# A graph layer behind a layer norm: halves contiguous in DRAM, moments spread out, inversion in five operations

**Profile.** The page is one execution under the profiler, slowest core; times in us unless marked ns, Lnnn a source line. Parts: engine busy times, 40 slices in busy tenths (PEclk is TensorE's granted clock), DMA queues, the critical chain, the costliest instruction groups (busy, mean ns, idle before and its releaser), DMA issues.

```text
span 744.6 us, 8423 instructions
## 1 busy us (share of the span) xinstructions
PE 735.9 (99%) x3249; PEld 604.1 (81%) x3249; DVE 653.0 (88%) x524; ACT 564.4 (76%) x449; POOL 9.0 (1%) x21
## 2 busy tenths in 40 slices
PE   7999999999999999999999999999999999999998
PEld 5777888888888888888888888888888888888886
DVE  5999999999999999988888888888888888888875
ACT  6877787888778888877877677787777777777773
POOL 0000000000000000000000000000000000000000
PEclk9999999999999999999999999999999999999999
DMA  8999999999999999999999999999999999999990
GB/s 323 421 421 382 405 381 418 380 412 408 382 417 374 419 399 391 377 396 382 419 379 396 370 361 384 376 393 383 364 391 388 364 387 365 382 389 373 381 376 26
DMA packets 42855, 281.69 MB, mean 378 GB/s; under 512 B 4992, under 2 KB 5504, under 8 KB 10304
## 3 DMA queue, kind: packets, MB, share of 16 engines
q1 hardware_dynamic: 41616, 277.24, 95.0%
q0 software_dynamic: 1200, 3.93, 1.3%
HBM read 276.96 MB, written 4.19 MB: 378 GB/s over the span
## 4 chain that ended last, share of the span: by engine, by line
PE 92%; DVE 3%; DMA 3%; ACT 1%; issue 0%; SPq 0%; DVEq 0%; ACTq 0%
PE bank L437 30%; PE bank L428 29%; PE bank L431 29%; DMA raw<-adj_in 3%; DVE a_lo L309 2%; PE bank L448 1%; ACT a_hi L218 1%; PE bank L470 0%; PE bank L454 0%; PE bank L471 0%; PE bank L469 0%; PE bank L455 0%; PE bank L453 0%; ACT a_hi L212 0%; ACT h L226 0%
## 5 line engine op out<-in xcount | busy, mean ns | idle before, releaser
L309 DVE TENSOR_TENSOR a_lo<-raw,a_hi 128x2048 fp32r<-128x2048 f32 x254 | 579.7, 2288 | 74.5 <-PE bank L437 62.6
L218 ACT CAST a_hi<-raw 128x2048 fp32r<-128x2048 f32 x254 | 484.8, 1915 | 153.8 <-PE bank L437 137.9
L437 PE MATMUL bank<-a_lo,h_hi 128*128 128x512 f32 x1020 | 273.8, 390 | 1.2 <-DVE a_lo L309 1.1
L428 PE MATMUL bank<-a_hi,h_hi 128*128 128x512 f32 x1016 | 273.5, 391 | 1.1 <-ACT a_hi L218 1.0
L431 PE MATMUL bank<-a_hi,h_lo 128*128 128x512 f32 x1016 | 271.7, 389 | 0.0
L437 PEld LDWEIGHTS bank<-a_lo,h_hi 128*128 128x128 f32 x1020 | 190.8, 188 | 43.8 <-DVE a_lo L309 4.3
L431 PEld LDWEIGHTS bank<-a_hi,h_lo 128*128 128x128 f32 x1016 | 190.8, 188 | 40.0
L428 PEld LDWEIGHTS bank<-a_hi,h_hi 128*128 128x128 f32 x1016 | 189.3, 188 | 40.3 <-issue 1.9
L226 ACT ACTIVATE h<-base,shift,rstd 128x128 f32<-128x128 f32 x128 | 52.9, 483 | 0.0
L323 DVE BATCH_NORM_STATS2 moments<-base 128x6 f32<-128x128 f32 x64 | 18.0, 286 | 2.9 <-DMA base<-x_in 2.9
L205 POOL DMA_DIRECT2D out<-strip_sb x15 | 8.3, 551 | 707.2 <-DVE strip_sb L372 707.2
(11 more groups left out here) (55 smaller groups left out, 103.2 us busy)
## 6 DMA issues: line engine op xcount, KB each, us to landing
raw<-adj_in SPq DMA_DIRECT2D x254, 1024.0 KB, 7.1
strip_sb<-x_t_in SPq DMA_DIRECT2D x16, 256.0 KB, 7.1
out<-strip_sb POOLq DMA_DIRECT2D x15, 256.0 KB, 6.7
base<-x_in SPq DMA_DIRECT2D x6, 512.0 KB, 8.5
raw<-adj_in SPq DMA_DIRECT2D x4, 512.0 KB, 7.5
base<-x_in SPq DMA_DIRECT2D x4, 256.0 KB, 8.5
out<-strip_sb SPq DMA_DIRECT2D x2, 128.0 KB, 1.8
w<-w_t_in SPq DMA_DIRECT2D x2, 64.0 KB, 6.1
```

Source lines behind the costliest of these rows:

```text
L218: nc.scalar.copy(a_hi[:, c % HI, :], raw[:, c % RAW, :]).then_inc(hi_ready, 1)
L309: nc.vector.tensor_tensor(a_lo[:, c % LO, :], raw[:, c % RAW, :], a_hi[:, c % HI, :].bitcast(F32), ALU.subtract).then_inc(lo_ready, 1)
L428: nc.tensor.matmul(bank[:], h_hi[:, tile, :], a_hi[:, c % HI, n * BANK:(n + 1) * BANK], start=first, stop=False)
L437: mm = nc.tensor.matmul(bank[:], h_hi[:, tile, :], a_lo[:, c % LO, n * BANK:(n + 1) * BANK], start=False, stop=last)
```

**Old kernel.**

| | before |
|---|---|
| median of 3 runs | 745.9 us (745.89 to 746.18) |
| profiled execution, its own time | 746.38 us |
| its span in the profile | 744.6 us |
| TensorE busy | 735.9 us, 99% of the span |
| VectorE busy | 653.0 us, 88% |
| ScalarE busy | 564.4 us, 76% |

**Reference program.**

```python
def _layernorm(x, axis=-1, eps=1e-05):
    m = jnp.mean(x, axis=axis, keepdims=True)
    v = jnp.var(x, axis=axis, keepdims=True)
    return (x - m) / jnp.sqrt(v + eps)

# x (8192, 128), adj (8192, 8192), W (128, 256), b (128), all float32
h = jnp.maximum(_layernorm(x, axis=-1), 0.0)
neigh = adj @ h
out = x + h @ W[:, :128].T + neigh @ W[:, 128:].T + b
```

**Modification.** Three things change. The host stores each of the first two chunks as two contiguous halves of 512 KB, and the loads follow; before, each half was 128 rows of 4 KB at a stride of 8 KB. The list of chunks behind which moments are gathered becomes one tile at a time, from tiles 4 to 23 at chunks 1 to 4, 9 to 12, 14, 15, 17, 18, 20 to 22 and 24 to 28, and the pieces of `x` are loaded ahead of chunks 3, 8, 13 and 18 in place of 2, 5, 9 and 13; with `GATHERED`, batches 1 to 4 are inverted behind splits 5, 13, 19 and 29 in place of 4, 10, 16 and 28. The correction of the reciprocal root takes one operation fewer: with `var_eps` four times as large, the root gives `y` of half the size, and `(3 - var_eps*y*y) * y` is the corrected value.

```diff
--- before.py
+++ after.py
@@ -45,13 +45,12 @@
 
 
 BATCHES = [(0, 4), (4, 8), (8, 12), (12, 16)] + [(a, a + 8) for a in range(16, TILES, 8)]
-GATHER = {1: (4, 5), 2: (5, 7), 3: (7, 8), 5: (8, 9), 6: (9, 10), 8: (10, 11), 9: (11, 12),
-          11: (12, 13), 12: (13, 14), 14: (14, 15), 15: (15, 16)}
-GATHER.update({17 + 3 * (n // 2) + n % 2: (16 + n, 17 + n) for n in range(8)})
+GATHER = {c: (t, t + 1) for t, c in enumerate((1, 2, 3, 4, 9, 10, 11, 12, 14, 15, 17, 18,
+                                               20, 21, 22, 24, 25, 26, 27, 28), 4)}
 for first in range(24, TILES, 8):
     GATHER.update({2 * first - 19 + 2 * n: (first + n, first + n + 1) for n in range(8)})
 GATHERED = {i: max(c for c, (a, b) in GATHER.items() if b <= BATCHES[i][1]) for i in range(1, len(BATCHES))}
-X_AT = {2: 1, 5: 2, 9: 3, 13: 4} | {2 * BATCHES[i][0] - 21: i for i in range(5, len(BATCHES))}
+X_AT = {3: 1, 8: 2, 13: 3, 18: 4} | {2 * BATCHES[i][0] - 21: i for i in range(5, len(BATCHES))}
 CONSTS_AT = 60
 
 HALVED = 2
@@ -174,7 +173,8 @@
             load_x(0)
             for n in range(2 * HALVED):
                 half = slice(n % 2 * CHUNK // 2, (n % 2 + 1) * CHUNK // 2)
-                sp.dma_start(raw[:, n // 2, half], adj[n // 2, :, half]).then_inc(half_loaded[n], 16)
+                place = adj[n // 2, n % 2 * P // 2:(n % 2 + 1) * P // 2, :].rearrange("a (b m) -> (a b) m", b=2)
+                sp.dma_start(raw[:, n // 2, half], place).then_inc(half_loaded[n], 16)
             for c in range(HALVED, CHUNKS):
                 if c in X_AT:
                     load_x(X_AT[c])
@@ -330,7 +330,7 @@
             def add_eps(i):
                 a, b = BATCHES[i]
                 dve.wait_ge(mean_var_ready, b)
-                nc.vector.tensor_scalar(var_eps[:, a:b], mean_var[:, a:b, 1], EPS, None, ALU.add).then_inc(var_ready, 1)
+                nc.vector.tensor_scalar(var_eps[:, a:b], mean_var[:, a:b, 1], EPS, 4.0, ALU.add, ALU.mult).then_inc(var_ready, 1)
 
             def invert(i):
 
@@ -338,15 +338,14 @@
                 v, y, s = var_eps[:, a:b], guess[:, a:b], scratch[:, a:b]
                 dve.wait_ge(std_ready, i + 1)
                 nc.vector.reciprocal(y, std[:, a:b]).then_inc(newton_step, 1)
-                dve.wait_ge(newton_step, 5 * i + 1)
+                dve.wait_ge(newton_step, 4 * i + 1)
                 nc.vector.tensor_tensor(s, v, y, ALU.mult).then_inc(newton_step, 1)
-                dve.wait_ge(newton_step, 5 * i + 2)
+                dve.wait_ge(newton_step, 4 * i + 2)
                 nc.vector.tensor_tensor(s, s, y, ALU.mult).then_inc(newton_step, 1)
-                dve.wait_ge(newton_step, 5 * i + 3)
-                nc.vector.tensor_scalar(s, s, -0.5, 1.5, ALU.mult, ALU.add).then_inc(newton_step, 1)
-                dve.wait_ge(newton_step, 5 * i + 4)
-                nc.vector.tensor_tensor(rstd[:, a:b], y, s, ALU.mult).then_inc(newton_step, 1)
-                dve.wait_ge(newton_step, 5 * i + 5)
+                dve.wait_ge(newton_step, 4 * i + 3)
+                nc.vector.scalar_tensor_tensor(out=rstd[:, a:b], in0=s, scalar=3.0, in1=y, op0=ALU.subtract,
+                                               op1=ALU.mult, reverse0=True).then_inc(newton_step, 1)
+                dve.wait_ge(newton_step, 4 * i + 4)
                 nc.vector.scalar_tensor_tensor(out=shift[:, a:b], in0=mean_var[:, a:b, 0], scalar=-1.0,
                                                in1=rstd[:, a:b], op0=ALU.mult, op1=ALU.mult).then_inc(norm_ready, 1)
 
@@ -553,6 +552,9 @@
     blocks = np.empty((CHUNKS, P, CHUNK), np.float32)
     for c, (t, e) in enumerate(ORDER):
         blocks[c] = adj[e * CHUNK:(e + 1) * CHUNK, t * P:(t + 1) * P].T
+    for c in range(HALVED):
+
+        blocks[c] = blocks[c].reshape(P, 2, CHUNK // 2).transpose(1, 0, 2).reshape(P, CHUNK)
     blocks[FIRST:] = (adj[wide:].reshape(GROUPS - WIDE, BANK, STRIP_CHUNKS, PER, P).transpose(0, 2, 4, 3, 1)
                       .reshape(CHUNKS - FIRST, P, CHUNK))
     arrays = {
```

**Estimate beforehand.** TensorE bounds the kernel after the start, VectorE until then. Savings against new waits summed to 1.7 us slower with the halves no faster, 0.2 us slower at full rate; about 1 us taken: 746.9 us, range 744.6 to 748.2.

**Effect.** New time over old: 1.0021, so close to no change.

| | before | after |
|---|---|---|
| median of 13 runs | 745.9 us (745.27 to 746.55) | 747.57 us (747.24 to 748.48) |
| ratio after to before | | 1.0021, 95% interval 1.0013 to 1.003 |
| span of the profiled execution | 744.6 us | 745.8 us |

A forecast was written before the change was run, and what follows sets the result against it.

The forecast's parts named there:

- Only what moves that last stall, or sets up a later one, moves the end.: After the start TensorE is full at 2.73 us per chunk; its last stall ends at 62.71 us, behind a VectorE split.
- The losses of TensorE: Late splits 7, 15 and 31 cost TensorE about 1.1 us at chunks 7 and 15, 1.4 at 31, 0.5 at 32.
- The lighter VectorE: Two gathered tiles and an inversion go behind split 17, two earlier inversions shorten by 0.2 us each: about 2.3 us less.
- the halves no faster: Case where contiguous halves of the first chunks do not speed up transfers: chunk 17 at 62.5 us, total 1.7 us slower.
- The halves at full rate: Contiguous halves lift 317 GB/s at 5 to 10 us to 419; transfers up to 2 us sooner, 1.5 for TensorE; even bet.
- The other side: Faster transfers, and VectorE far enough ahead at splits 13 and 29 that ScalarE's waits cost nothing: about 743.5 us; faster 0.13.

**Why the prediction was right.**

The forecast was about 1 us slower, 746.9 us, and the kernel took 747.57 us against 745.9: 1.7 us slower. The forecast held "within 0.2%" for likeliest (0.50) and gave "slower by over 0.2%" 0.37; the ratio, 1.0021 (1.0013 to 1.003), lies on the border of the two. The main cause was named by it and is shown by the runs. With one gather a chunk, batches 1, 2 and 4 are inverted on VectorE behind its splits 5, 13 and 29, one or more chunks later than before, just when ScalarE wants them behind its own splits 6, 14 and 30. ScalarE waited 3.6 us in three places. Its next cast came late each time, so VectorE idled for 1.97, 1.55 and 1.97 us before its splits 7, 15 and 31, and TensorE, which both feed, had no reserve: it lost 1.55, 1.17 and 1.57 us there. With `h` made one chunk later on ScalarE and all else as changed, the kernel took 742.74 us, 4.8 us less; with only these three inversions moved later in the kernel before, it took 748.99 us, 2.9 us more.

- "Only what moves that last stall, or sets up a later one, moves the end." This held to a tenth of a microsecond. The last stall of TensorE moved from chunk 17 (62.71 us) to chunk 32 (104.74 us); the end of chunk 32 came 1.17 us later, and the profiled span grew by 1.2 us. The new kernel was ahead by 2.04 us at chunk 6 and still by 0.86 us at chunk 30, and two losses of 1.57 and 0.46 us behind that more than used it up.
- The losses of TensorE were sized at 1.1 us at chunk 7, 1.1 at 15, 1.4 at 31 and 0.5 at 32, 4.1 us in all. They were 1.55, 1.17, 1.57 and 0.46 us, 4.75 in all, and there was one of 0.48 us at chunk 16, which the forecast doesn't name and where the kernel before lost 0.68. The places were right, the sum a little low.
- The lighter VectorE: gathers and an inversion moved behind chunk 17 and two inversions shortened. Chunk 17 ended 0.82 us sooner, against a forecast of 0.2 us with the halves no faster. The start was earlier than that case assumed: the cast of chunk 2 began at 12.70 us and not at 14.39, 1.7 us sooner in place of 0.6. How much of this is the change isn't shown, since two executions with the same loads differed by 0.7 us there. With the old lists of gathers, the shorter inversion and the contiguous halves together took 745.23 us beside 746.08, a difference whose interval reaches no gain at all.
- The halves at full rate: an even bet on up to 2 us in the transfers, 1.5 of them for TensorE. This was the poor term. Even by the two rates it named it was too large: what 317 GB/s moves in 5 us, 419 GB/s moves in 3.8, which is 1.2 us. The stretch from 5 to 10 us rose from 317 to 351 GB/s and not to 419, and a kernel with the old halves reached 370 there in another execution. With the halves alone the kernel took 745.4 us, 0.7 us less than before, with an interval that reaches no gain at all; the profile shows 0.3 us at the end.
- The size. With the halves no faster, the forecast's sum was 1.7 us slower, and that is the difference of the medians. That they agree so closely is in part luck: in the profiles the lead at chunk 17 was 0.6 us larger and the two losses behind it together 0.1 us larger than in this sum, so the spans differ by 1.2 us; the rest of the difference of the medians comes from the profiled execution of before, which was 0.5 us above its median.
- The other side, no cost of the new waits and 743.5 us, needed VectorE far enough ahead. It wasn't at any of the three: at chunk 31 the split came 1.97 us after VectorE was free. With the waits taken away by a later `h` the kernel went below that figure, to 742.74 us, and without the halves at full rate (355 GB/s from 5 to 10 us).

Left open: whether making `h` one chunk later would help the kernel before too, with its old lists, was not tried. In that kernel TensorE lost 0.02, 0.26, 0 and 0 us at chunks 7, 15, 31 and 32, and with the three inversions moved later 1.56, 1.36, 0.77 and 0.48, so the waits, and not the place of `h` alone, make most of the losses there. But the 4.8 us are what the later `h` gave the changed kernel, not the exact price of the waits nor a measure of the new lists' worth. The shorter inversion was not timed alone, and what the layout of the halves alone brings isn't settled either, beyond 0 to 1.3 us.

**What to carry to other kernels.**

When work is moved off a busy engine to the rate of use, look at who waits for its result in program order: an engine that works through its list in order can pay for a late small result with a late start of its next large operation. Write down behind which operation of the producer the result comes and behind which one of the consumer it is wanted, and leave time between the two; here, having ScalarE ask one chunk later was worth 4.8 us of 747.6. And sum gains and losses up to the last stall of the limiting engine: an early lead counts only by what the later stalls leave of it. Here 2.04 us at chunk 6 had become 0.86 at chunk 30, and stalls of 2.03 us followed.

**What was new about the hardware.**

The rate of the first 5 us of transfers was 200 to 215 GB/s in the four profiles with contiguous halves and 169 and 176 in the two with halves at a stride; from 5 to 10 us it was 337 to 355 against 317 and 370, which overlap. Either layout reached 419 to 431 GB/s from 10 to 15 us. So most of the slow start isn't explained by the stride; what does explain it stays open.

In the inversions, VectorE's operations on 128 x 4 floats took 0.16 to 0.17 us each and those on 128 x 8 floats 0.17, the reciprocal up to 0.20, and one followed another every 0.20 us or so: dropping one of six saves 0.2 us at either width. The Trainium skill's page "VectorE: DVE Perf Modes", section "The TRN2 errata — SBUF-src ops pay a fixed extra latency per instruction", states a fixed cost for each instruction that weighs most on small operands. This trace agrees, as far as twice the width added 0.03 us at most; it can't show where the cost comes from.
